# x and the gate in the place of the B rows, x loaded behind the scans, and all statistics of y ahead of one square root

**Profile.** How to read it: one execution, slowest core, us unless ns; L and a number is a source line. 1 busy time by engine, 2 the same in 40 slices (tenths; PEclk the granted TensorE clock), 3 DMA queues, 4 the chain that set the end, 5 groups by cost and what they waited for, 6 DMA issues and landing times. The chain is left out here.

```text
span 1366.8 us, 39393 instructions; the slowest of 8 cores (1350.4 to 1366.8 us)
## 1 busy us (share of the span) xinstructions
PE 985.2 (72%) x16926; PEld 739.5 (54%) x16926; DVE 1119.8 (82%) x991; ACT 956.3 (70%) x1375; POOL 1044.8 (76%) x372
## 2 busy tenths in 40 slices
PE   4985027787878777777777778687878778755775
PEld 2331025676766666666656656566656566612463
DVE  2980057999999999999998999999999999615977
ACT  3447127797978888887978878888879788723224
POOL 0000049999999999999999999999999999523304
PEclk9998558999999999999999999999999998966877
DMA  3129985756566575757577675668686771093001
GB/s 71 35 73 303 261 174 132 153 112 157 116 145 135 110 154 113 161 117 155 104 141 169 152 150 122 157 135 162 139 174 120 175 143 36 18 186 65 1 1 47
DMA packets 140692, 173.41 MB, mean 127 GB/s; under 512 B 98694, under 2 KB 108646, under 8 KB 139238
## 3 DMA queue, kind: packets, MB, share of 16 engines
q1 hardware_dynamic: 139654, 160.41, 54.9%
q10 hardware_dynamic: 864, 10.49, 2.5%
HBM read 135.71 MB, written 35.13 MB: 125 GB/s over the span
## 5 line engine op out<-in xcount | busy, mean ns | idle before, releaser
L680 POOL TENSOR_TENSOR u<-dtx,reps 128x2048 f32<-128x2048 f32 x192 | 878.0, 4621 | 14.7 <-DMA reps<-rows 14.7
L728 DVE TENSOR_TENSOR_SCAN arena<-dA,state,u 128x1024 f32<-128x1024 f32 x288 | 656.6, 2331 | 34.3 <-POOL u L680 29.4
L810 PE MATMUL pT<-ident,arena 128*128 128x128 f32 x3072 | 485.5, 306 | 145.3 <-ACT hT L759 73.3
L753 ACT ACTIVATE dA<-dt,Aneg 128x1024 f32<-128x1024 f32 x384 | 431.8, 1125 | 176.0 <-DVE arena L728 147.3
L810 PEld LDWEIGHTS pT<-ident,arena 128*128 128x128 f32 x3072 | 408.5, 197 | 212.1 <-ACT hT L759 104.9
L759 ACT ACTIVATE hT<-pT 128x512 f32<-128x512 f32 x768 | 418.6, 596 | 39.7 <-PE pT L810 39.0
L823 PE MATMUL ybank<-hT,arena 128*32 128x64 f32 x12288 | 282.5, 229 | 130.1 <-ACT hT L759 97.1
L823 PEld LDWEIGHTS ybank<-hT,arena 128*32 128x32 f32 x12288 | 204.7, 113 | 198.7 <-ACT hT L759 129.7
L728 DVE TENSOR_TENSOR_SCAN arena<-dA,u 128x1024 f32<-128x1024 f32 x96 | 213.9, 2272 | 67.0 <-POOL u L680 61.9
L669 POOL TENSOR_TENSOR dtx<-dt,x 128x1024 f32<-128x1024 f32 x48 | 116.2, 2422 | 170.0 <-DMA x<-xs 170.0
L710 DVE TENSOR_TENSOR arena<-pmask,ccol 128x512 f32<-128x512 f32 x128 | 80.7, 670 | 1.3 <-PE ybank L823 1.3
(11 more groups left out here) (138 smaller groups left out, 593.1 us busy)
## 6 DMA issues: line engine op xcount, KB each, us to landing
reps<-rows SPq DMA_DIRECT2D x256, 256.0 KB, 8.2
dt<-dts SPq DMA_DIRECT2D x96, 256.0 KB, 5.0
x<-xs SPq DMA_DIRECT2D x96, 256.0 KB, 5.1
ytok<-yout SPq DMA_DIRECT2D x192, 64.0 KB, 3.5
dts<-arena ACTq DMA_DIRECT2D x4, 2048.0 KB, 25.3
yprev<-ytok SPq DMA_DIRECT2D x96, 64.0 KB, 3.8
xs<-p_by_rows SPq DMA_DIRECT2D x8, 384.0 KB, 3.0
xs<-arena SPq DMA_DIRECT2D x2, 1536.0 KB, 12.7
```

The costliest lines, as they stand in the source:

```text
L680: nc.gpsimd.tensor_tensor(u[:, P % UP, :, :], dtx2[:, X % 2, :].unsqueeze(1).broadcast_to([128, 2, SEG]), reps[:, rep_slot(step, j), :, :] ...
L728: nc.vector.tensor_tensor_scan(h[:, G % HQ, np, turn], dA[:, U % 2, turn], u[:, U // 2 % UP, U % 2, turn], state[:, col:col + 1] if step % ...
L753: nc.scalar.activation(dA[:, U % 2, :], dt2[:, X % DT_RING, :], ACT.Exp, scale=keep["Aneg"][:, col:col + 1]).then_inc(exp_done, 1)
L810: last = nc.tensor.transpose(pT[:, n % 2, m * 128:(m + 1) * 128], quad[:, 4 * b + m:NP * SEG:TB], keep["ident"][:, :])
```

**Starting point.**

| | before |
|---|---|
| median of 3 runs | 1368.84 us (1367.22 to 1373.84) |
| profiled execution's own time | 1368.55 us |
| its span, slowest core | 1366.8 us |
| spans of the 8 cores | 1350.4 to 1366.8 us |
| VectorE busy | 1119.8 us (82%) |
| GpSimd busy | 1044.8 us (76%) |
| TensorE busy | 985.2 us (72%) |
| ScalarE busy | 956.3 us (70%) |
| last y of the scans stored, issue begins | 1192.82 us |
| phase 3 | about 1197 to 1310 us |

**Reference program.**

```python
# layer 0: state-space scan over four directions (two orders of the 64x64 image, each forward and back)
y0 = ys[:, 0] + ys[:, 2, :, ::-1]                       # row order
y1 = ys[:, 1] + ys[:, 3, :, ::-1]                       # column order
y = y0 + y1 in row order                                # 4096 tokens x 192
y = (y - mean) * rsqrt(var + 1e-05) * out_norm_w + out_norm_b
y = y * silu(z)                                         # z = x @ in_proj_w[192:].T
x = x + y @ out_proj_w.T                                # 4096 tokens x 96
# layer 1: token layernorm, linear attention (no softmax), layernorm, quantised two-layer net
```

**Modification.** The buffers of x in phase 3 and of the gate take the place of `reps`, which becomes a tile kept over the phases (phase 1's row buffers lie there too). The four loads of x are issued at the end of phase 2, and that block waits for them. The loads of y go first in phase 3. GpSimd adds all chunks of y first; VectorE takes all statistics of y, then one reciprocal over all of them behind one square root; the loop keeps only the normalisation of y.

```diff
 # kept_tiles
+        "reps": sb("reps", [128, 12 * SEG]),
+        "x_loaded": sem("x_for_z_loaded"),
 # phase 1
-        by_rows = sb("p1_by_rows", [HALF, CT, L])
+        by_rows = keep["reps"][0:HALF, 0:CT * L].rearrange("p (t l) -> p t l", t=CT)
-        xd = sb("p1_xd", [128, L])
+        xd = keep["reps"][:, CT * L:(CT + 1) * L]
 # phase 2
-        reps = sb("reps", [128, REP_RING, 2, SEG])
+        reps = keep["reps"][:, :].rearrange("p (r m t) -> p r m t", r=REP_RING, m=2)
...
+            sp.wait_ge(u_done, PAIRS)
+            for e in range(NSEG):
+                sp.dma_start(keep["reps"][0:C, e * SEG:(e + 1) * SEG], a["xT"][:, e * SEG:(e + 1) * SEG]).then_inc(keep["x_loaded"], 16)
             for parity in range(2):
                 sp.wait_ge(y_stored[parity], 64 * (TILES // 2))
+            sp.wait_ge(keep["x_loaded"], 16 * NSEG)
 # phase 3
-        xin = sb("p3_xin", [C, L])
+        xin = keep["reps"][0:C, 0:L]
-        gate = sb("p3_gate", [HALF, CT, L])
+        gate = keep["reps"][0:HALF, L:3 * L].rearrange("p (t l) -> p t l", t=CT)
-            load_x(0)
             load_y(0)
-            load_x(1)
+            load_y(1)
             for dst, src in ((norm[:, :, :], a["norm"]), (wo[:, :, :], a["wo"])):
                 sp.dma_start(dst, src).then_inc(w_loaded, 16)
-            load_y(1)
             for e in range(2, NSEG):
-                load_x(e)
                 load_y(e)
 # GpSimd
-            add_orders(0)
+            for e in range(NCH):
+                add_orders(e)
             for i in range(NCH + 3):
-                if chunk(i + 1):
-                    add_orders(i + 1)
 # VectorE
             def y_normalise(e):
-                dve.wait_ge(ysd_done, e + 1)
-                need(dve, yn_done, e - 1)
-                nc.vector.reciprocal(yr[:, e % 2, :], ysd[:, :]).then_inc(yr_done, 1)
-                dve.wait_ge(yr_done, e + 1)
                 need(dve, norm_mm, e - 1)
...
+            for e in range(NCH + 1):
+                if chunk(e):
+                    y_statistics(e)
+                if chunk(e - 1):
+                    y_aggregate(e - 1)
+            dve.wait_ge(ysd_done, 1)
+            nc.vector.reciprocal(yr[:, :], ysd[:, :]).then_inc(yr_done, 1)
+            dve.wait_ge(yr_done, 1)
             for i in range(NCH + LAST):
                 if chunk(i):
-                    y_statistics(i)
-                if chunk(i - 1):
-                    y_normalise(i - 1)
-                if chunk(i):
-                    y_aggregate(i)
+                    y_normalise(i)
 # ScalarE, behind the silus
+            act.wait_ge(ymv_done, NCH)
+            nc.scalar.activation(ysd[:, :], ymv[:, :, 1], ACT.Sqrt, bias=eps[:, :]).then_inc(ysd_done, 1)
...
-                if chunk(i):
-                    act.wait_ge(ymv_done, i + 1)
-                    need(act, yr_done, i)
-                    nc.scalar.activation(ysd[:, :], ymv[:, i % 2, :, 1], ACT.Sqrt, bias=eps[:, :]).then_inc(ysd_done, 1)
 # TensorE
-                if e % 2 == 0:
-                    pe.wait_ge(x_loaded[e // 2], 16)
```

More of the change, by code:

```diff
@@ L473, in _, with phase2 @@
                 project_dt(n)
-def phase2(nc, xs, rows, dts, ytok, keep):
+def phase2(nc, a, xs, rows, dts, ytok, keep):
     STEPS = NK * NSEG
@@ L881, in phase3 @@
         aff = sb("p3_aff", [HALF, 2, CT, CH])
-        gate = sb("p3_gate", [HALF, CT, L])
[L883 to L886, removed]
+        gate = keep["reps"][0:HALF, L:3 * L].rearrange("p (t l) -> p t l", t=CT)
+        yst = sb("p3_yst", [128, 2, 4, 6])
+        ymv = sb("p3_ymv", [128, TJ, 2])
+        ysd = sb("p3_ysd", [128, TJ])
+        yr = sb("p3_yr", [128, TJ])
         eps = sb("p3_eps", [128, 1])
@@ L901, in phase3 @@
         late_loaded = sem("p3_late_loaded")
-        x_loaded = [sem(f"p3_x_loaded_{e}") for e in range(NSEG)]
         y_loaded = [sem(f"p3_y_loaded_{e}") for e in range(NSEG)]
@@ L953, in load_y @@
                     sp.dma_start(y_cols[odd * W:(odd + 1) * W, part, :], by_columns[odd, :, part, :]).then_inc(y_loaded[e], 16)
-            def load_x(e):
-                part = slice(e * SEG, (e + 1) * SEG)
-                sp.dma_start(xin[:, part], a["xT"][:, part]).then_inc(x_loaded[e], 16)
-            load_x(0)
             load_y(0)
-            load_x(1)
+            load_y(1)
             for dst, src in ((norm[:, :, :], a["norm"]), (wo[:, :, :], a["wo"])):
                 sp.dma_start(dst, src).then_inc(w_loaded, 16)
-            load_y(1)
             for e in range(2, NSEG):
-                load_x(e)
                 load_y(e)
@@ L1007, in y_statistics @@
                 dve.wait_ge(y_done, e + 1)
-                need(dve, ymv_done, e)
+                need(dve, ymv_done, e - 1)
                 for j in range(4):
-                    last = nc.vector.bn_stats(yst[:, j, :], y_rows[:, 4 * e + j, :])
+                    last = nc.vector.bn_stats(yst[:, e % 2, j, :], y_rows[:, 4 * e + j, :])
                 last.then_inc(yst_done, 1)
@@ L1014, in y_aggregate @@
                 dve.wait_ge(yst_done, e + 1)
-                need(dve, yn_done, e - 1)
                 for j in range(4):
-                    last = nc.vector.bn_aggr(ymv[:, e % 2, j, :], yst[:, j, :])
+                    last = nc.vector.bn_aggr(ymv[:, 4 * e + j, :], yst[:, e % 2, j, :])
                 last.then_inc(ymv_done, 1)
             def y_normalise(e):
-                dve.wait_ge(ysd_done, e + 1)
-                need(dve, yn_done, e - 1)
-                nc.vector.reciprocal(yr[:, e % 2, :], ysd[:, :]).then_inc(yr_done, 1)
-                dve.wait_ge(yr_done, e + 1)
                 need(dve, norm_mm, e - 1)
-                for j in range(4):
-                    last = nc.vector.tensor_scalar(yn[:, e % 2, j, :], y_rows[:, 4 * e + j, :], ymv[:, e % 2, j, 0:1],
-                                                   yr[:, e % 2, j:j + 1], ALU.subtract, ALU.mult)
+                for j in range(4 * e, 4 * e + 4):
+                    last = nc.vector.tensor_scalar(yn[:, e % 2, j % 4, :], y_rows[:, j, :], ymv[:, j, 0:1], yr[:, j:j + 1],
+                                                   ALU.subtract, ALU.mult)
                 last.then_inc(yn_done, 1)
             def residual(e):
-                if e % 2 == 0:
-                    dve.wait_ge(x_loaded[e // 2], 16)
                 dve.wait_ge(out_mm, e + 1)
@@ L1440, in build @@
         phase1(nc, a, xs, rows, dts, keep)
-        phase2(nc, xs, rows, dts, ytok, keep)
+        phase2(nc, a, xs, rows, dts, ytok, keep)
         x1 = sb("x1", [C + 1, L])
```

**After the run.** New time over old: 0.9922, so faster.

| | before | after |
|---|---|---|
| median of 5 runs | 1369.06 us (1367.22 to 1373.84) | 1360.14 us (1358.54 to 1361.92) |
| ratio after to before | | 0.9922, 95% interval 0.9904 to 0.9941 |
| span of the profiled execution, slowest core | 1366.8 us | 1356.8 us |
| VectorE busy on it | 1119.8 us | 1106.5 us |

The account below looks back on a forecast made before the run. The stage behind the scans was taken as bound first by its loads, DMA full at 208 GB/s, then by VectorE. A loop 9 us shorter less a start 1 us later made 8 us: 1361 us, range 1354 to 1368.

Parts of the forecast that it names:

- Scan block ends later: End of the scan block: it waits for x to land, so y loads begin near 1204 instead of 1197.65, 6.5 us later.
- x out of the loaded queue: Load queue of the stage behind the scans: without x's 1.57 MB at 208 GB/s, it gets 7.5 us back.
- First normalisation 1 us later: Start of the y loop: last y lands about as before, then adds, statistics, root; start near 1244.5, 1 us later.
- Loop 9 us shorter: Normalisation loop: six chunks' statistics at 1.9 us and GpSimd's y additions leave; gate product and matmuls keep part; 9 us gained.
- The other side: Stage behind the scans: x lands at loaded-queue rate, y 5 us later, TensorE limits loop gain to 4 us; 1371 us.

**Why the prediction came out, and where two of its terms missed.**

The kernel took 1360.14 us where 1361 was predicted. The main cause of the gain is the shorter loop on VectorE in phase 3, made by the order "all additions and statistics of y, one square root, then the loop": that order alone, with x loaded as before, took 1359.15 us against 1369.42. The early x loads added nothing on top of it. By themselves, with y worked chunk by chunk as before, they reach the same time, 1359.28 us, by a loop that starts sooner and is no shorter.

- **Scan block ends later (6.5 us forecast).** The first y load was to slip from 1197.65 to 1204. Over the eight cores it slipped by 7.7 us behind the last y store, 2.4 to 10.1. With the x loads issued ahead of that store it is 2.0 and the kernel takes 1352.38 us: the wait is real, and costs 8 us. The mechanism was right, its size a little small: the last x was to land 8.0 us behind the store, by the 7.4 us of one load at the kernel's start, and landed 9.6 us behind it.
- **x out of the loaded queue (7.5 us back).** Of two kernels that both take the statistics first, the one with x among the y loads needs 45.4 us from the first y load to the first normalisation, the one with early x 38.8: 6.6 us back, where 7.5 were forecast. So early x was to gain 1.0 us by these two terms, and cost 1.1.
- **First normalisation 1 us later: this step failed.** Counted from the last y store it is 4.9 us later (44.0 to 48.9). The forecast said that the last y lands about when it did and that two additions and a root follow. The first half of that held: the last y lands 42.4 us behind the store before and 42.7 after. But before, the first normalisation didn't wait for the last y; it waited for the last silu, behind the last x, and came only 1.6 us after the last y had landed. Now all that follows the last y stands ahead of it, two additions, the statistics, the root and the reciprocal, and it comes 6.2 us after the landing. To wait for all of y costs 3.8 us by itself: statistics first with x as before starts its loop at 47.8.
- **Loop 9 us shorter: the term was mis-sized.** It is 14.2 us shorter, 52.0 to 37.8. Six chunks of statistics at 1.9 us were counted, 11.4 in all, and part of it taken off again for TensorE. What was missed is that the 32 normalisations fell from 23.6 to 10.1 us of VectorE time. With the 11.4 of the statistics that is some 24 us of VectorE work, an estimate; the loop gave back 14.2, as TensorE paces it now. The forecast laid the 3.27 us of a chunk's normalisations to the additions on GpSimd. The row that it named stands beside a gate product, when all additions were over (the two rows are shown below). Taking the additions out of the loop alone gave 3.7 us of loop, and normalisations of 3.3 us stayed; putting 1.5 us of statistics per chunk back into the new loop brought chunks of 3.4 us back and the kernel to 1368.31 us. So the statistics did double harm: their own time, and a phase in which the normalisations of one chunk met the gate product of another.
- **The two misses nearly cancelled.** The way to the loop was taken 4 us too short and the gain of the loop 5 us too small: 14.2 - 4.9 leaves 9.3 us, against 9 - 1 = 8 forecast and 8.9 measured. That the total hit better than its terms is luck.
- **The other side (x lands at the loaded queue's rate, TensorE takes over, 1371 us).** Both its parts partly came: the block end was later than forecast, and TensorE does set the new loop, busy 19.9 of 20 us in the middle of it. But it does so at a length of 38 us, not 48.

Why do the halves not add? Early x alone gives 1359.28 us, statistics first alone 1359.15, both 1360.14. Early x frees the square roots: the silus end at 1225 on the slowest core, and a loop chunk by chunk can start 13.7 us sooner (30.3 us behind the last store against 44.0), and works while y is loading. One square root for all of y gives just that back, since it waits for the last quarter; on the slowest core ScalarE stands idle for 17.9 us between the table and the root. Each half shortens the way to the same end once, and the pair hides the first half's gain behind the last y load.

On why a normalisation and a GpSimd operation exclude each other (timeline before):

```profile
1278.76 3.27 DVE L1027 TENSOR_SCALAR p_yn<-arena,p_ymv,p_yr 128x192 f32<-128x192 f32 x4
...
1279.43 2.48 POOL L993 TENSOR_TENSOR p_gate<-p_gate,p_aff 96x1024 f32<-96x1024 f32 x1 [5.22 <-ACT p_aff L1119]
```

Before the change, chunks of four normalisations that met a gate product alone took 3.3 us instead of 1.25, and the longest single normalisation took 4.15 us, against 0.37 for the shortest. The Trainium skill, "SBUF — State Buffer", section "Who interferes with whom", has it that `tensor_scalar` in a two-port mode takes a port pair that VectorE shares with GpSimd, an exclusive lock held for the whole instruction, so that the second to issue fully blocks. The traces agree: 7.75 us for four of them, through two products and two additions that left hardly a gap; and the chunk at 1278.76 ends at 1282.03, 0.1 us after the product beside it. GpSimd itself loses little: a product takes 2.35 us elsewhere and 2.48 here, where it is issued beside a running normalisation. In which mode VectorE ran, no row says.

Open is how the 14.2 us divide exactly. Additions alone gave 3.7 and the repeated statistics took 5.7; the 4.8 us that remain were taken apart by no run. The reciprocal and the wait for a root in each chunk are candidates only. TensorE's clock is no candidate for the whole: in stretches of 10 us from 1255 it was granted 0.68, 0.81 and 0.81 after the change, and 0.72, 0.62 and 0.86 before. No run joined the loop chunk by chunk with x loaded ahead of the last store.

**What to carry to other kernels.**

When an engine paces a loop, look at the duration of one and the same instruction in its groups and in the timeline: a mean of 799 ns beside a least of 367 can be time that another engine takes away, and the timeline shows whether its operations stand beside the long ones. Moving small work out of the loop can return more than that work, where it moves the rest out of the collision. Before a batch operation ("one root for all") is put behind all loads, check whether a load that was just sped up had opened the way for an earlier start. And a prefetch that a block end waits for must be issued where there is still work to hide it: a few lines further up in the same queue it was worth 8 us here.

**What the runs showed of the hardware.**

- Four x loads of 1.57 MB together, issued right behind the last y store, kept the block open for 8 us more, although the profile gives them 6.5 us as the median from issue to landing: it is the last of them that counts, and it landed 9.6 us behind the end of the store's issue (mean of the cores).
- The z matmuls took 967 ns each while they waited for x quarter by quarter (granted clock 0.67 in each stretch of 10 us from 1205 to 1235), and 750 ns when x was there from the start and TensorE was busy for 18.8 of 20 us (granted clock 0.67 from 1205 to 1215, then 0.84). These are means between the two levels of 1.2 and 2.4 GHz. In the changed kernel it gained nothing, since y came later.
